# Moving the first loads, one state update, the order of the output projection, and the last tile's quantiser in an attention and feed-forward kernel

## The edit

1. The key weights, the first chunk of x and the value weights (twelve loads) are issued on GpSimd ahead of the branch, into places that all three programs share. The bias columns `bc` and the matrices `fT`, whose loads stood between them, stay in the programs and so are issued behind them. The order of the branches is turned round.
2. The state update of chunk 0 moves from the end of chunk 1 to the end of chunk 2, ahead of that of chunk 1.
3. In the output projection the tiles after the first run each bank's chain of 16 matmuls as a whole, where it was 12 for each bank and then 4 for each; all scalings of `wob` on VectorE stand earlier.
4. The last tile's norm, maximum, rounding, clip and scaling are done in two halves of 1024 columns, the first on VectorE, and it is transposed in two DMAs. The first S sums stand before it.
5. The T sums have a semaphore for each of T1 to T4, and each product waits for its own; columns whose rows exclude the last tile come first.
6. The first four down loads are issued ahead of the fourth up load. The last down product of the first tile's banks is begun on six of eight row blocks.

The core of the diff:

```diff
+        first_load(wkb[0], wk[0], d_wk[0])
+        for q in range(4):
+            first_load(xs[0][q], xT[0, q], d_x[0][q])
+        for h in range(1, 4):
+            first_load(wkb[h], wk[h], d_wk[h])
+        for q in range(4):
+            first_load(wvb[q], wv[0, q], d_wv[q])
+
         core = nc.partition_id()
-        with nc.If(core % 4 < 1):
-            program(SPLITS[0])
+        with nc.If(core % 4 > 2):
+            program(SPLITS[2])
...
-                    kload(0, 0)
-                    xload(0)
                     load(bc[:, :], cols, d_c)
                     for i in range(4):
                         load(fT[i][:, :], fw[i], d_f[i])
-                    for h in range(1, 4):
-                        kload(0, h)
-                    vload(0)
                     xload(1)
...
-                        if c > 0 and not a:
+                        if c > 0 and not a and n != 1:
+                            if n == 2:
+                                SUchunk(0)
                             SUchunk(n - 1)
...
+                    def wo_tile(tt, os_):
+                        e.wait_ge(v_u, 4 * (tt - 1) + os_ + 1)
+                        if os_ == 0:
+                            for g in (1, 2, 3):
+                                o_ready(g, tt)
+                        wo_part(tt, os_, 0, 16)
...
-                            wo_first(tt, os_)
+                            wo_tile(tt, os_)
...
-                        wo_last(tt)
...
+                        e.wait_ge(v_T1, 4)
                         prod(u, 5, banks(u)[1], rwh[u % 3][1][:, 0:1024], xb["T1"], True)
...
-                        e.wait_ge(v_T, 16)
...
+                        e.wait_ge(v_p, 124)
+                        for a in range(4):
+                            down_last(a, 0, 6)
                         e.wait_ge(v_p, 128)
...
-                        e.wait_ge(a_y, tt + 1)
-                        e.reduce_max(am[r][:, :], acc[tt][:, :], axis=AX.X,
-                                     apply_absolute_value=True).then_inc(v_sm, 1)
+                        if last:
+                            e.wait_ge(v_y, tt + 1)
+                            e.tensor_scalar(acc[tt][:, 0:1024], acc[tt][:, 0:1024], rs[r][:, :], nm[r][:, :],
+                                            op0=ALU.mult, op1=ALU.add).then_inc(v_sm, 1)
+                            e.wait_ge(v_sm, b + 3)
+                            e.reduce_max(am2[:, 0:1], acc[tt][:, 0:1024], axis=AX.X,
+                                         apply_absolute_value=True).then_inc(v_sm, 1)
+                            e.wait_ge(a_y, tt + 1)
+                            e.reduce_max(am2[:, 1:2], acc[tt][:, 1024:2048], axis=AX.X,
+                                         apply_absolute_value=True).then_inc(v_sm, 1)
...
+                        if tt == O - 1:
...
+                            clip(r, 3 * tt + 4, 0, 1024)
+                            e.wait_ge(d_xq[tt - 2], 16)
+                            dequant(r, 0, 1024)
+                            e.wait_ge(a_t, tt + 1)
+                            clip(r, 3 * tt + 5, 1024, 2048)
+                            dequant(r, 1024, 2048)
...
-                        if tt < O - 1:
-                            quant2(tt - 1)
+                        quant2(tt - 1)
                         for os_ in range(2, 4):
                             resid(tt, os_)
-                        if tt == O - 1:
-                            quant2(tt - 1)
                         stats(tt)
-                        if tt == O - 1 and not plain:
-                            tsums(0)
                         quant1(tt)
-                    if not plain:
-                        tsums(1)
+                        if tt == O - 2 and O == 7:
+                            S31(0)
+                            S24(0)
                     quant2(O - 1)
                     if not plain:
-                        S31(0)
-                        S24(0)
-                        tsums(2)
-                        tsums(3)
+                        if O > 7:
+                            S31(0)
+                            S24(0)
+                        for t in early:
+                            tsums31(t)
+                            tsums24(t)
+                        for t in late:
+                            tsums31(t)
+                        for t in late:
+                            tsums24(t)
...
+                        for q in range(4):
+                            dload(q)
                         for u in range(3, NU):
                             e.wait_ge(p_P[4], u - 2)
                             uload(u)
-                            if u == 3:
-                                for q in range(4):
-                                    dload(q)
```

More of the change, by code:

```diff
@@ L66, in sem @@
             return root.enter_context(nc.semaphore(name))
[L69 to L89, removed]
         c_po = sem("c_po")
@@ L141, in build_nc @@
         v_S = sem("v_S")
-        v_T = sem("v_T")
+        v_T3, v_T1, v_T2, v_T4 = [sem(f"v_T{i}") for i in (3, 1, 2, 4)]
         p_P = [sem(f"p_P{i}") for i in range(8)]
@@ L154, in build_nc @@
         d_out = sem("d_out")
+        wkb = [at_(f"wkb{h}", 37 + 4 * h, 2048, BF16) for h in range(4)]
+        wvb = [at_(f"wvb{q}", 53 + 4 * q, 2048, BF16) for q in range(4)]
+        xs = [[at_(f"xs{s}_{q}", 85 + 16 * s + 4 * q, 2048, BF16) for q in range(4)] for s in range(3)]
         def program(split):
@@ L204, in at, with xq_there @@
                 return at_(name + tag, kib, ncols, dtype)
+            xsl = [n % 3 for n in range(NT)]
+            def xq_there(e, t):
+                e.wait_ge(d_xq[t], 16 if t < O - 1 else 32)
             sl = [(n + 2 - NT) % 3 for n in range(NT)]
-            ox = at("ox", 5, O * 2048, BF16)
+            X1, X2, X3 = [85 + 16 * xsl[NT - i] for i in (1, 2, 3)]
+            kz = 195 if plain else 0
+            fT = [at(f"fT{i}", kz + 0.25 * i, 128, BF16) for i in range(4)]
+            mask4 = at("mask4", kz + 1, 512, BF16)
@@ new lines, in program @@
+            bc = at("bc", kz + 2, 5, F32)
+            eps5 = at("eps5", kz + 2.0625, 1, F32)
+            eps8 = at("eps8", kz + 2.125, 1, F32)
+            mag = at("mag", kz + 2.1875, 1, F32)
+            ssq = [at(f"ssq{i}", kz + 2.25 + 0.0625 * i, 4, F32) for i in range(2)]
+            srt = [at(f"srt{i}", kz + 2.375 + 0.0625 * i, 4, F32) for i in range(2)]
+            rst = [at(f"rst{i}", kz + 2.5 + 0.0625 * i, 4, F32) for i in range(2)]
+            st = [at(f"st{i}", kz + 2.75 + 0.25 * i, 24, F32) for i in range(2)]
@@ new lines, in program @@
+            mv = [at(f"mv{i}", kz + 3.25 + 0.0625 * i, 2, F32) for i in range(2)]
+            sd = [at(f"sd{i}", kz + 3.375 + 0.0625 * i, 1, F32) for i in range(2)]
+            rs = [at(f"rs{i}", kz + 3.5 + 0.0625 * i, 1, F32) for i in range(2)]
+            vy = [at(f"vy{i}", kz + 3.625 + 0.0625 * i, 1, F32) for i in range(2)]
+            sd2 = [at(f"sd2{i}", kz + 3.75 + 0.0625 * i, 1, F32) for i in range(2)]
+            rs2 = [at(f"rs2{i}", kz + 3.875 + 0.0625 * i, 1, F32) for i in range(2)]
@@ new lines, in program @@
+            am = [at(f"am{i}", kz + 4 + 0.0625 * i, 1, F32) for i in range(2)]
+            am2 = at("am2", kz + 4.625, 2, F32)
+            ra = [at(f"ra{i}", kz + 4.125 + 0.0625 * i, 1, F32) for i in range(2)]
+            qs = [at(f"qs{i}", kz + 4.25 + 0.0625 * i, 1, F32) for i in range(2)]
+            ds_ = [at(f"ds{i}", kz + 4.375 + 0.0625 * i, 1, F32) for i in range(2)]
+            nm = [at(f"nm{i}", kz + 4.5 + 0.0625 * i, 1, F32) for i in range(2)]
+            ox = at("ox", 0 if plain else 5, O * 2048, BF16)
@@ L210, in program @@
             oxv = ox[:, :].rearrange("p (j c) -> p j c", j=16)
-            xq = at("xq", 5, O * 2048, F16)
+            xq = at("xq", 0 if plain else 5, O * 2048, F16)
             xqv = xq[:, :].rearrange("p (j c) -> p j c", j=16)
[L213 to L230, removed]
+            wqb = [at(f"wqb{h}", 69 + 4 * h, 2048, BF16) for h in range(4)]
+            kfm = [at(f"kfm{s}", 133 + 12 * s, 2048, BF16) for s in range(3)]
@@ new lines, in program @@
+            ktm = [at(f"ktm{s}", 137 + 12 * s, 2048, BF16) for s in range(3)]
+            vtm = [at(f"vtm{s}", 141 + 12 * s, 2048, BF16) for s in range(3)]
+            q2 = [at(f"q2{s}", 169 + 4 * s, 2048, BF16) for s in range(2)]
+            kb = [at(f"kb{s}", 177 + s, 512, BF16) for s in range(3)]
+            t1 = [at(f"t1{s}", 180 + 2 * s, 512, F32) for s in range(2)]
+            ms = [at(f"ms{s}", 184 + s, 512, BF16) for s in range(2)]
+            sq = at("sq", 186, 512, F32)
+            sbf = [at(f"sbf{s}", 188 + s, 512, BF16) for s in range(2)]
@@ L233, in xq_ @@
+            orm = [at(f"orm{s}", 190 + s, 512, BF16) for s in range(2)]
+            iot = at("iot", 193, 512, F32)
             def xq_(n, q):
                 w = 128 * sizes[n % NCH]
```

(116 more changed lines are left out.)

80 lines of the change are left out of this document (49 added, 31 removed).

## The computation

```python
def proj(w):
    return (x @ w.T).reshape(B, L, H, dk).transpose(0, 2, 1, 3)
q, k, v = (proj(wq), proj(wk), proj(wv))
q = (q @ fq1_w.T + fq1_b) * (q @ fq2_w.T + fq2_b)
k = (k @ fk1_w.T + fk1_b) * (k @ fk2_w.T + fk2_b)
...
kv = jnp.einsum('bhncd,bhnce->bhnde', kc, vc)   # of each chunk of 64 rows
kv = jnp.cumsum(kv, axis=2)
...
o = (inter + intra).reshape(B, H, L, dk)
o = o * jax.lax.rsqrt(jnp.mean(o * o, axis=-1, keepdims=True) + EPS) * norm_w
attn = o.transpose(0, 2, 1, 3).reshape(B, L, D) @ wo.T
...
x = _layernorm(x + attn, axis=-1)
xq = activation_quant(rms_norm(x))          # 127 / max, round, clip, per row
g = jax.nn.silu(ternary_matmul(xq, W_g))    # ternary_matmul(x, w) = x @ sign(w).T, H = 8192
u = ternary_matmul(xq, W_u)
x = _layernorm(x + ternary_matmul(g * u, W_d), axis=-1)
```

## The kernel as it stood

| what | value |
|---|---|
| time, median of 3 runs (lowest to highest) | 2396.7 us (2383.47 to 2609.16) |
| the profiled execution's own time | 2394.09 us |
| its span on core 7, the slowest | 2392.3 us |
| spans of cores 0 to 7 | 2203.8, 2372.7, 2368.1, 2386.6, 2198.9, 2385.1, 2357.9, 2392.3 us |
| mean granted clock of core 7 | 0.987 |
| busy on core 7: TensorE, VectorE, ScalarE, GpSimd | 2280.1, 1077.0, 822.2, 213.5 us |
| TensorE busy on core 7 in 0 to 130, 130 to 1150, 1150 to 1345, 1345 to 2330 and 2330 to 2393 us | 79.25, 1020.00, 146.96, 983.68, 50.19 us |
| DMA share in the same five stretches | 0.96, 0.58, 0.48, 0.52, 0.29 |

### Profiler output for the unedited kernel

The page is one execution under the profiler, slowest core; times in us unless marked ns, Lnnn a source line. Parts: engine busy times, 40 slices in busy tenths (PEclk is TensorE's granted clock), DMA queues, the critical chain, the costliest instruction groups (busy, mean ns, idle before and its releaser), DMA issues.

```text
span 2392.3 us, 34691 instructions; the slowest of 8 cores (2198.9 to 2392.3 us)
## 1 busy us (share of the span) xinstructions
PE 2280.1 (95%) x11584; PEld 1100.9 (46%) x11584; DVE 1077.0 (45%) x1709; ACT 822.2 (34%) x993; POOL 213.5 (9%) x404
## 2 busy tenths in 40 slices
PE   3799999999999999999895899999999999999998
PEld 1344544445444444445342444444444444444443
DVE  0111232113311232112577566666666666666656
ACT  0111121112211122112133554555545555455553
POOL 2100101001100001000100101001010010101100
PEclk9899999999999999999998999999999999999999
DMA  7964577446655377545651655464554545555453
GB/s 116 166 76 89 92 121 130 88 85 115 128 94 89 73 138 132 88 89 93 170 88 27 116 96 101 85 106 87 99 99 87 106 83 103 94 92 106 86 100 123
DMA packets 154599, 242.68 MB, mean 101 GB/s; under 512 B 103344, under 2 KB 103344, under 8 KB 152752
## 3 DMA queue, kind: packets, MB, share of 16 engines
q0 software_dynamic: 56912, 208.83, 47.9%
q1 hardware_dynamic: 97504, 31.47, 7.9%
HBM read 410.26 MB, written 7.34 MB: 175 GB/s over the span
## 4 chain that ended last, share of the span: by engine, by line
PE 89%; DVE 4%; issue 3%; DMA 2%; ACT 1%; another core or an unknown queue 1%; POOL 0%; DVEq 0%; POOLq 0%; ACTq 0%; SPq 0%
PE ps L557 28%; PE ps L329 22%; PE ps L368 18%; PE ps L612 14%; DMA wvb<-wv 2%; PE ps L379 1%; PE ps L383 1%; PE ps L396 1%; PE ps L623 1%; PE ps L502 1%; DVE acc L840 1%; DVE am L870 1%; ACT acc L1190 1%; DMA rwb<-wg 1%
## 5 line engine op out<-in xcount | busy, mean ns | idle before, releaser
L329 PE MATMUL ps<-xs,wkb 128*128 128x512 bf16 x2048 | 467.4, 383 | 35.9 <-DMA xs<-xT 31.1
L368 PE MATMUL ps<-wvb,xs 128*128 128x512 bf16 x2048 | 453.8, 379 | 0.8 <-DMA wvb<-wv 0.8
L716 DVE CAST kb<-ps 128x512 bf16<-128x512 f32 (+1 forms) x160 | 108.6, 678 | 632.4 <-PE ps L329 629.9
L612 PE MATMUL ps<-db,pb 128*128 128x512 bf16 x1568 | 393.2, 379 | 0.0
L557 PE MATMUL ps<-xq,rwh 128*128 128x448 f16 x1536 | 314.1, 355 | 33.6 <-DVE T L893 25.6
L329 PEld LDWEIGHTS ps<-xs,wkb 128*128 128x128 bf16 x2048 | 200.1, 99 | 275.6 <-issue 47.1
L1014 DVE TENSOR_TENSOR acc<-ps,acc 128x512 f32<-128x512 f32 x392 | 262.1, 687 | 108.0 <-PE ps L612 108.0
L368 PEld LDWEIGHTS ps<-wvb,xs 128*128 128x128 bf16 x2048 | 199.7, 98 | 239.4 <-issue 1.2
L1100 ACT ACTIVATE t<-ps,bc 128x512 f32<-128x512 f32 (+1 forms) x160 | 108.8, 680 | 522.2 <-PE ps L379 522.1
L1236 ACT COPY cc<-ps 128x448 f32<-128x448 f32 x256 | 135.4, 530 | 373.0 <-PE ps L557 365.5
L1208 ACT ACTIVATE rwh<-rwb 128x2048 f16<-128x2048 bf16 x128 | 244.1, 1909 | 7.9 <-DMA rwb<-wg 6.5
(11 more groups left out here) (94 smaller groups left out, 1671.6 us busy)
## 6 DMA issues: line engine op xcount, KB each, us to landing
xs<-xT POOLq DMA_DIRECT2D x128, 512.0 KB, 9.5
rwb<-wg POOLq DMA_DIRECT2D x64, 512.0 KB, 7.0
rwb<-wu POOLq DMA_DIRECT2D x64, 512.0 KB, 7.1
db<-wd POOLq DMA_DIRECT2D x60, 512.0 KB, 9.8
wkb<-wk POOLq DMA_DIRECT2D x16, 512.0 KB, 11.8
wvb<-wv POOLq DMA_DIRECT2D x16, 512.0 KB, 11.3
wqb<-wq POOLq DMA_DIRECT2D x16, 512.0 KB, 20.6
wob<-wo POOLq DMA_DIRECT2D x16, 512.0 KB, 9.3
```

The source lines that it names most:

```text
L329: m = e.matmul(PS[bank][:, 0:128 * (sizes[c] - lo)], wv_[:, dt, :], xq_(n, q)[:, i, 128 * lo:], start=(dt == 0), stop=(dt == 15))
L368: m = e.matmul(PS[tt % 2][:, :], xq_(n, q)[:, i, tt * 128:(tt + 1) * 128], wv_[:, i, :], start=(dt == 0), stop=(dt == 15))
L612: m = e.matmul(PS[4 + i % 4][:, :], pb[(4 * k + r) % 8][:, tt * 128:(tt + 1) * 128], dbv[os_][:, r, :], start=(r == 0), stop=(r == 3))
L716: e.tensor_copy(kb[j % 3][:, 0:w], PS[bank][:, 0:w]).then_inc(v_kb, 1)
```

## Measured

Faster: a run takes 1.3% less time than it did.

The changed kernel takes 2358.78 us (median of 4 executions, 2358.08 to 2359.58) against 2383.47, 2392.23 and 2396.7 us of the kernel before: a ratio of 0.9866, 95% interval 0.9831 to 0.9901, so faster by 1.3%.

A forecast was written before the change was run, and what follows sets the result against it. The prediction took the slowest core (2392.3 us) as bound by TensorE waiting, not its speed. Terms 15 + 7 + 8 + 6 + 2 = 38 us off 2392 gave about 2354 us, median time about 2356; it predicted 2354, range 2332 to 2378.

The forecast's parts named there:

- Nothing counted for the first loads: Kernel start: first load leaves at about 4 us, but constants queue behind twelve loads, first small matmul near 50 us; gain nothing.
- The later state update takes 15 us off: State update a chunk later: the 14.1 us wait for transposed keys goes, with a slow TensorE restart; 15 us.
- Of 12.7 us idle in the output projection, 7 go: Output projection: of TensorE's 12.7 us idle, 7 us were to go.
- Quantiser in halves and T sums in steps: 8 us: Last tile's chain: half-width passes on two engines, only late sums behind; one 25.6 us wait ends some 8 us earlier.
- Down weights ahead: 6: Down weights loaded ahead of the fourth up load: most of 8.4 us of waits behind late evictions goes, 6 us.
- The last product's head start: 2: Last product begun early: 2 us, an estimate.
- The way to slower that the prediction named: Constants landing far later behind twelve loads, transposes pushed back too, cost more than the 38 us gained; time about 2410 us.

## Looking back

### Why the prediction was right, and where its terms were off

The time, 2358.78 us, lies 5 us above the forecast of 2354 and inside 2332 to 2378; the forecast's own sum had given 2354 for the span and 2356 for the time. The main cause of the outcome is that TensorE's waits in three places went: the wait for the first transposed keys (14.1 us, 16.25 with the slow restart behind it), the late scalings of the output weights (10.8 us in the output projection; with them put back alone the kernel took 2371.8 us, 13 more), and the four down loads that stood ahead of a gate load (7.2 us in the up stage; with them put back alone some 6 us returned there on the slowest core, and the kernel took 2365.8 to 2367.3 us in most executions).

- **Nothing counted for the first loads.** At the start this was right, and for the reason given: the bias columns queue behind all twelve loads and land at 44.5 us (forecast 49), and TensorE then waits until 47.08 us for the small matrices loaded behind them. The second chunk begins 1.25 us earlier, and with the old start put back it begins as early (71.72 and 71.78 us). With the constants put ahead of the later loads it began 14.6 us earlier, and core 7 ended 10.5 us earlier (the kernel took 2354.2, 2354.4 and 2370.4 us, another core being the last).
- **The later state update takes 15 us off.** The size was right, 16.25, but the cause was named too narrowly: on the slowest core either of two parts does it. Before, the transpose's packets shared the DMA engines with queued loads and took 51.8 us to land; with the loads 15 us earlier it lands in 8.3. With the update alone put back to the end of the second chunk, no wait returned on that core (the kernel took 2362.0 and 2364.7 us). With the old start alone put back, loads inside the programs and branches in their old order, the transpose took 41.3 us again, and the later update hid it (2359.3 to 2372.3 us). So the step that failed is counting nothing for the loads over the whole kernel: their effect lay not at the start but at the state update, near 100 us, and on cores 1, 2, 5 and 6, which end 6 to 10 us later with the old start. The loads moved ahead had already removed what this term names, so that its size fits doesn't confirm its cause.
- **Of 12.7 us idle in the output projection, 7 go.** The stage gained 10.8. The term left out the clock: behind the waits TensorE ran at a mean granted clock of 0.77, and the same 448 matmuls were busy 104.8 us before and 99.8 after. With the scalings put back alone the stage took 122.4 us, as long as before (121.2). The whole chains, the other part there, gave nothing that shows: groups of 64 matmuls that make a tile start 15.4 us apart after (1214.44 and 1229.80 us), and a tile took 15.3 us before (1227.01 to 1242.34).
- **Quantiser in halves and T sums in steps: 8 us.** The passage from the output projection to the first T1 product gained 3.3; this term was mis-sized most. The reason given was that half-width passes on two engines shorten the last tile's chain and only the late sums come behind it. The halves were worth 1.6 us: with the last tile in one piece alone the passage took 32.2 us, against 30.6. VectorE's chain bounds the passage, and its busy time there hardly fell (26.75 and 26.49 us), since the halves brought it 2.0 us of work that ScalarE had done; its gaps fell from 7.1 to 4.1 us. A cost was left out, too: the first four S sums, 3.0 us, now stand on VectorE ahead of the last tile's residual, inside the passage (1243.86 to 1246.9 us), where before they ran while VectorE had to wait for the last transpose anyway (1295.41 to 1298.5, the transpose there at 1300.4). What they cost was not tested.
- **Down weights ahead: 6.** It was 7.2 in the up stage: with those loads behind, the next gate load took 14.9 us to land, and 6.1 us with them ahead. With them put back alone, 4.1 us of wait and 1.7 us of slower matmuls returned.
- **The last product's head start: 2.** From the last product of the up stage to the last store it gained 0.2 us (60.9 to 60.7). TensorE began its last down products 2.7 us sooner behind that product (4.2 and 1.5 us), but VectorE's additions, 7.0 us for a tile, set the pace there: it began the second tile's 17.06 us behind that product before and 16.95 after.
- **Left out: the end.** From the last store's issue to the end the slowest core took 3.6 us before and 7.9 after. With the old order of the branches and the old start put back, core 7 took 3.7: its program stands in the first branch after, and has to jump over the others at its end.

The way to slower that the prediction named, constants that land far later with the transposes pushed back, did not come: the columns landed 4.5 us ahead of the forecast, and the first transpose landed sooner than before.

The terms were 15 + 7 + 8 + 6 + 2 = 38; measured are 1.3 + 16.3 + 10.8 + 3.3 + 7.2 + 0.2 - 4.3 = 34.8, which is the 34.6 of the spans but for rounding. Misses of both signs cancelled, so the close total is better than its terms.

### What to carry to other kernels

Look at what a small early transfer queues behind: large loads moved ahead brought nothing at the first step while the constants that it reads queued behind them, and 14.6 us when these went ahead too. When two parts of a change could each remove the same wait, put each back alone, or the credit goes to the wrong one; look at every core, since what is enough on one may not be on another. A wait on TensorE costs its length and the slower clock behind it. A chain on one engine yields its gaps and the work that can leave the stretch, so sum that engine's busy time there first, and count what a split adds to it.

### What the runs showed of the hardware

**The place of a program among the branches costs at its end.** The last store's issue and the end on core 7: 2388.67 and 2392.3 us before, when its program stood in the innermost else, and 2349.78 and 2357.7 after, when it stands in the first branch. SyncE's last store, before and then after:

```profile
2388.67 0.33 SPq L1484 DMA_DIRECT2D out<-acc  x1
```

```profile
2349.78 0.33 SPq L1559 DMA_DIRECT2D out<-acc  x1
```

All cores agree: the program in the innermost else ends 3.6 to 3.8 us after its last store (cores 3 and 7 before, cores 0 and 4 after), every other one 7.1 to 9.2 us. The traces also show what lies in the longer end: behind the last store's issue, the DMA queues of kind "instruction" (q8 and q14) move 5 to 8 packets on each core with the long end, on core 7 after 6, five of them between 2354 and 2356 us, and none on the four with the short one. The old order of the branches, put back, gives the same split: 3.6 and 3.7 us without such packets on cores 3 and 7, 8.4 to 9.6 us with them on the others. The Trainium skill, page "Runtime: NRT & Kernel Launch", section "Instruction fetch mechanics", says that a taken branch out of the fetched window has to wait for a fetch of its target; the traces agree with it, since only programs that jump over others at their end load instructions there. No run takes the fetch away and leaves the branch, so that it is the whole of the 4.3 us isn't shown.

**A transpose shares the DMA engines with the loads packet by packet.** While 2258 load packets went out in 53 us before, 2529 packets of transposes did, though the transposes are 0.64 MB and the loads 8.21 MB; from 72 to 104 us the counts agree within two packets in every 4 us. So a transpose of small packets takes as long as about as many large ones, 51.8 us before, and 8.3 us when few loads are left. The Trainium skill, page "DMA: Bandwidth & Descriptors", section "Queues, rings and completion order", says that a DMA engine takes turns between queues by whole packets; the one-to-one count of the profile's packets agrees.
